# Making the rotary heads of a grouped-query attention inside the attention instead of in a stage of their own

**Profile.** How to read it: one execution, slowest core, us unless ns; L and a number is a source line. 1 busy time by engine, 2 the same in 40 slices (tenths; PEclk the granted TensorE clock), 3 DMA queues, 4 the chain that set the end, 5 groups by cost and what they waited for, 6 DMA issues and landing times. The chain is left out here.

```text
span 3100.2 us, 37802 instructions
## 1 busy us (share of the span) xinstructions
PE 2530.4 (82%) x13622; PEld 975.4 (31%) x13622; DVE 2223.5 (72%) x3283; ACT 1368.9 (44%) x2211; POOL 647.5 (21%) x720
## 2 busy tenths in 40 slices
PE   3233999999999999999996495992459998389997
PEld 2221333333333333333332432220433333322232
DVE  7586999999999999998664345664456663456665
ACT  3111555555555555555554244452324445323332
POOL 1276433343333333320000200001002221100000
PEclk8555999999999999999998597896679999699999
DMA  3132111111111111110000000000000000000001
GB/s 110 33 103 84 54 50 50 47 52 45 53 45 55 45 52 45 52 28 1 1 1 1 5 1 1 1 1 4 0 0 1 2 1 1 1 16 1 1 1 28
DMA packets 50448, 83.27 MB, mean 27 GB/s; under 512 B 23216, under 2 KB 33456, under 8 KB 50272
## 3 DMA queue, kind: packets, MB, share of 16 engines
q0 software_dynamic: 24576, 67.14, 7.6%
q1 hardware_dynamic: 25696, 13.83, 1.7%
HBM read 78.11 MB, written 2.10 MB: 26 GB/s over the span
## 5 line engine op out<-in xcount | busy, mean ns | idle before, releaser
L1667 ACT ACTIVATE l0a_ex<-l0a_p_s 128x512 f32<-128x512 f32 x1024 | 555.9, 595 | 595.7 <-PE l0a_p_s L1531 592.8
L1828 DVE TENSOR_REDUCE l0a_down<-l0a_p_m 128x1 f32<-128x1024 f32 x512 | 624.8, 1220 | 139.0 <-PE l0a_p_m L1514 138.3
L1454 POOL DMA_INDIRECT tkd_patch<-pixels,tk_I_all x512 | 508.1, 992 | 714.8 <-DVE tkd_half L1738 573.0
L1543 PE MATMUL l0a_p_z<-l0a_ex,l0a_V_two 128*64 128x512 f32 x2048 | 553.5, 619 | 0.2 <-ACT l0a_ex L1667 0.2
L1531 PE MATMUL l0a_p_s<-l0a_q_full,l0a_K_two 64*128 64x512 f32 x2048 | 527.1, 593 | 10.1 <-ACT l0a_ex L1667 10.1
L1031 DVE TENSOR_REDUCE q1a_part<-q1a_p_r 128x4 f32<-128x512 f32 x288 | 180.1, 685 | 88.2 <-PE q1a_p_r L890 57.7
L994 ACT ACTIVATE q1a_ex<-q1a_p_s 128x1024 f32<-128x1024 f32 (+1 forms) x192 | 145.5, 808 | 182.7 <-PE q1a_p_s L937 182.6
L1514 PE MATMUL l0a_p_m<-l0a_K_bf,l0a_q_bf 64*128 64x512 bf16 x1024 | 203.0, 393 | 25.9 <-DVE l0a_down L1828 25.9
L2192 PE MATMUL m1e_p_a<-m_X_all,m1e_w_in 64*128 64x512 f32 x352 | 198.8, 645 | 17.9 <-DVE m1e_spread L2275 16.6
L2265 ACT ACTIVATE m1e_act_h<-m1e_p_a 128x512 f32<-128x512 f32 x176 | 105.1, 597 | 238.0 <-PE m1e_p_b L2192 238.0
L1531 PEld LDWEIGHTS l0a_p_s<-l0a_q_full,l0a_K_two 64*128 64x128 f32 x2048 | 198.4, 191 | 35.9 <-ACT l0a_ex L1667 20.8
(11 more groups left out here) (428 smaller groups left out, 3542.0 us busy)
## 6 DMA issues: line engine op xcount, KB each, us to landing
tks_patch<-patches SPq DMA_DIRECT2D x8, 1024.0 KB, 5.4
tkd_patch<-pixels,tk_I_all POOLq DMA_INDIRECT x512, 2.8
l0a_q_full<-l0a_shift SPq DMA_DIRECT2D x128, 4.0 KB
out_tokens<-g_hid SPq DMA_DIRECT2D x1, 2048.0 KB, 11.1
m1e_w_in<-w SPq DMA_DIRECT2D x2, 340.0 KB
q_Q_all<-q1a_shift SPq DMA_DIRECT2D x32, 4.0 KB
m1e_w<-w SPq DMA_DIRECT2D x1, 320.0 KB
l1a_q_full<-l1a_shift SPq DMA_DIRECT2D x16, 4.0 KB
```

The lines of the kernel that those rows point to most:

```text
L1454: nc.gpsimd.indirect_dma_start(out=patch[r][:, n, :], out_offset=None, in_=d["pixels"], in_offset=bass.IndirectOffsetOnAxis(ap=I_all[:, ta ...
L1543: nc.tensor.matmul(p_z[e * C:(e + 1) * C, :], V_two[:, b % 2, t, :], ex[:, (2 * u + e) % RE, :], start=(t == 0), stop=(t == T - 1)).then_i ...
L1667: nc.scalar.activation(ex[:, c % RE], p_s[c % 3][:], ACT.Exp).then_inc(exp_done, 1)
L1828: reduce(down[i % 2][:, t:t + 1], p_m[:], AX.X, ALU.max, negate=True).then_inc(m_taken, 1)
```

**Old kernel.**

| what | value |
|---|---|
| time, median of 3 | 3111.61 us (3110.62 to 3112.26) |
| profiled execution | 3101.93 us, its span 3100.2 us |
| TensorE (PE) busy | 2530.4 us, 82% |
| VectorE (DVE) busy | 2223.5 us, 72% |
| ScalarE (ACT) busy | 1368.9 us, 44% |
| GpSimd (POOL) busy | 647.5 us, 21% |
| first normalise begins | 2117.62 us |
| loads of the rotary stage issued | 2165.84 us |
| attention's first instruction | 2293.01 us |
| first scores of the attention | 2325.04 us |

**Reference program.**

```python
h = _rmsnorm(x, ln1_w)
q = (h @ wq.T).reshape(Bx, Tx, NH, HD).transpose(0, 2, 1, 3)
k = (h @ wk.T).reshape(Bx, Tx, NKV, HD).transpose(0, 2, 1, 3)
v = (h @ wv.T).reshape(Bx, Tx, NKV, HD).transpose(0, 2, 1, 3)
q = q * cos + _rotate_half(q) * sin
k = k * cos + _rotate_half(k) * sin
k = jnp.repeat(k, NREP, axis=1)
v = jnp.repeat(v, NREP, axis=1)
scores = jnp.einsum('bhtd,bhsd->bhts', q, k) / jnp.sqrt(jnp.float32(HD))
scores = jnp.where(causal[None, None], scores, jnp.float32(-1e+30))
att = jax.nn.softmax(scores, axis=-1)
y = jnp.einsum('bhts,bhsd->bhtd', att, v).transpose(0, 2, 1, 3).reshape(Bx, Tx, Cx)
x = x + y @ wo.T
```

**Patch.**

`rotary_heads` is deleted. Its work for a batch is cut into four steps, "x" (turn the tokens), "p" (project), "k" and "q" (turn the heads), which `grouped_attention` issues between its own units: batch 0 ahead of all row products, batches 1 and 2 partly between the first row products, and the others two batches ahead of their scores. The projection is done in float32 without a split, two 128-token tiles per transpose. The steps take their banks from the same three, in the fixed order; banks that ScalarE empties have a counter of their own. Queries and keys are kept for three batches instead of eight. The bfloat16 copy of the queries moves from VectorE to GpSimd. The mask is built and the buffers are cleared on GpSimd beside the two normalises, and the block between them is gone.

```diff
-def rotary_heads(nc, tag, xn, ident, ident_bf, wqkv, rope, V_all, Q_all, Q_bf, K_all):
...
-def grouped_attention(nc, tag, xs, ident, ident_bf, w_o, V_all, Q_all, Q_bf, K_all, K_four, masks):
+def grouped_attention(nc, tag, xs, xn, ident, ident_bf, wqkv, rope, w_out, V_all, q_n, k_n, K_four, mask):
...
+    FIRST = -AHEAD - 3
     NR = 3
+    NB = 3
...
         def number(*key):
             use[key] = len(use)
+            sem = r_copied if key[0] in ("x", "k", "q") else r_taken
+            taken.append((sem, sum(s is sem for s, _ in taken) + 1))
...
+        def rotary(n):
+            if n < FIRST + 3:
+                return [("x", 0), ("p", 0), ("kq", 0)][n - FIRST]
+            b, u = divmod(n, NU)
+            kind, b = {NU - 2: ("x", b + 3), NU - 1: ("p", b + 3), 0: ("k", b + 2), 4: ("q", b + 2)}.get(u, ("", 0))
+            return (kind, b) if 0 < b < B else ("", 0)
...
         @block.gpsimd
         def _(pool):
...
+            def cast(b):
+                need(pool, k_spread, NH * (b + 1) - 2)
+                taken_by_now(pool, "q", b, 1)
+                nc.gpsimd.tensor_copy(Q_bf[:, b % NB], Q_all[:, b % NB]).then_inc(q_cast, 1)
...
                 if u == 5 and b + 2 < B:
                     need(pool, cleared, 2 * diagonals(n))
                     spread(b + 2, range(NH))
+                    cast(b + 2)
...
         @block.tensor
         def _(pe):
             def bank(*key):
-                need(pe, r_taken, use[key] - NR + 1)
+                if use[key] >= NR:
+                    sem, count = taken[use[key] - NR]
+                    pe.wait_ge(sem, count)
                 return p_r[use[key] % NR]
+            def turn_x(b):
+                out = bank("x", b)
+                for j in range(T // 2):
+                    mm = nc.tensor.transpose(out[:, j * P:(j + 1) * P],
+                                             xn[:, b * T + 2 * j:b * T + 2 * j + 2, :].rearrange("p e c -> p (e c)"), ident[:])
+                mm.then_inc(r_made, 1)
+            def project(b):
+                out = [bank("p", b, r) for r in range(2)]
+                need(pe, w_scaled, 1)
+                taken_by_now(pe, "x", b)
+                for j in range(T // 2):
+                    for r in range(2):
+                        half = slice(r * C, (r + 1) * C)
+                        mm = nc.tensor.matmul(out[r][:, j * P:(j + 1) * P], x_T[half, j * P:(j + 1) * P], w_qkv[half],
+                                              start=True, stop=True)
+                        if j == T // 2 - 1:
+                            mm.then_inc(r_made, 1)
+            def turn_heads(kind, v, b, r):
+                out = bank(kind, b, r)
+                need(pe, rope_step, 12 * (b + 1))
+                for j in range(T // 2):
+                    mm = nc.tensor.transpose(out[:, j * P:(j + 1) * P],
+                                             v[:, r * (T // 2) + j].rearrange("p h d -> p (h d)"), ident[:])
+                mm.then_inc(r_made, 1)
...
                 if u == 9 and b + 1 < B:
                     turn_shift(b + 1)
+                make_heads(n)
...
         @block.scalar
         def _(act):
+            def keep_heads(n):
+                kind, b = rotary(n)
+                if kind == "x":
+                    if b > 0:
+                        need(act, r_made, use["p", b - 1, 1] + 1)
+                    copy_from(x_T[:], "x", b)
+                for one, v in (("k", K_all), ("q", Q_all)):
+                    if one in kind:
+                        for r in range(2):
+                            copy_from(v[:, b % NB, r * HS:(r + 1) * HS], one, b, r)
...
         @block.vector
         def _(dve):
+            def by_position(b, r):
+                step = 6 * (2 * b + r)
+                src = bank("p", b, r)[:].rearrange("p (t h d) -> p t h d", h=8, d=16)
+                cs = lambda k, lo, hi: tab[:, k, r:T:2, lo:hi].unsqueeze(2).broadcast_to([P, T // 2, 6, hi - lo])
+                need(dve, rope_step, step)
+                tt(t_cos[:], src[:, :, 0:6, :], cs(0, 0, 16), ALU.mult).then_inc(rope_step, 1)
+                tt(t_sin[:, :, :, 0:8], src[:, :, 0:6, 8:16], cs(1, 0, 8), ALU.mult).then_inc(rope_step, 1)
+                tt(t_sin[:, :, :, 8:16], src[:, :, 0:6, 0:8], cs(1, 8, 16), ALU.mult).then_inc(rope_step, 1)
+                nc.vector.tensor_copy(V_all[:, b * T + r:(b + 1) * T:2, :, 1:HD + 1], src[:, :, 6:8, :]).then_inc(r_taken, 1)
+                need(dve, rope_step, step + 3)
+                if b > 0 and r == 0:
+                    need(dve, r_made, use["q", b - 1, 1] + 1)
+                tt(q_n[:, r:T:2, :, 1:HD + 1], t_cos[:, :, 0:4], t_sin[:, :, 0:4], ALU.add).then_inc(rope_step, 1)
+                for e in range(2):
+                    tt(k_n[:, r:T:2, e:4:2, 1:HD + 1], t_cos[:, :, 4:6], t_sin[:, :, 4:6], ALU.add).then_inc(rope_step, 1)
...
-                with nc.Block() as block:
-                    @block.gpsimd
-                    def _(pool):
-                        nc.gpsimd.memset(masks_32[:], 0.0).then_inc(w_ready, 1)
...
-                        nc.gpsimd.memset(K_four[:], 0.0).then_inc(w_ready, 1)
-                        pool.wait_ge(w_ready, 5)
...
-                    normalise(nc, "q1v", xs, xn, rms=True, weight_row=ins["ln1"])
-                    rotary_heads(nc, "q1", xn, ident, ident_bf, ins["wqkv"], ins["rope"], V_all, Q_all, Q_bf, K_all)
...
+                normalise(nc, "n1", hid, xs, beside=begin)
+                normalise(nc, "q1v", xs, xn, rms=True, weight_row=ins["ln1"], beside=clear_keys)
+                grouped_attention(nc, "q1", xs, xn, ident, ident_bf, ins["wqkv"], ins["rope"], ins["woT"], V_all, q_n, k_n,
+                                  K_four, mask[:].rearrange("p h k -> p (h k)"))
```

More of the change, by code:

```diff
@@ L164, in attention_weights, with normalise @@
     return kept, 5 if biased else 3
-def normalise(nc, tag, x, out, rms=False, weight_row=None, bias_row=None, one=False):
+def normalise(nc, tag, x, out, rms=False, weight_row=None, bias_row=None, one=False, beside=None):
     HT = NT // 2
@@ L246, in _ @@
                 pool.wait_ge(ready, 2)
+            if beside is not None:
+                beside(pool)
 def channel_major(nc, tag, ident, V_all, K_all, K_bf):
@@ L571, in _ @@
             need(dve, h_done, 2 * N)
-def rotary_heads(nc, tag, xn, ident, ident_bf, wqkv, rope, V_all, Q_all, Q_bf, K_all):
[L579 to L614, removed]
-        @block.gpsimd
-        def _(pool):
[L618 to L726, removed]
-                                              start=(q == 0), stop=(q == 2))
-                mm.then_inc(projected, 1)
-            def turn_qk(b):
-                wait(pe, rope_step, 6 * b + 6)
-                wait(pe, q_kept, b)
-                wait(pe, k_kept, b)
-                for t in range(T):
-                    nc.tensor.transpose(p_k[:, t * P:(t + 1) * P], k_n[:, t].rearrange("p h d -> p (h d)"), ident[:])
-                    mm = nc.tensor.transpose(p_q[:, t * P:(t + 1) * P], q_n[:, t].rearrange("p h d -> p (h d)"), ident[:])
-                mm.then_inc(qk_turned, 1)
-            pe.wait_ge(w_split, 7)
-            turn_x(0)
-            project(0)
-            with pe.Fori(0, B - 1) as b:
-                turn_qk(b)
-                turn_x(b + 1)
-                project(b + 1)
-            turn_qk(B - 1)
@@ L778, in grouped_attention @@
         m = Scope(nc, ctx, tag + "a")
+        Q_all = m.sb("Q_all", [P, NB, S])
+        Q_bf = m.sb("Q_bf", [P, NB, S], BF16)
+        K_all = m.sb("K_all", [P, NB, S])
+        w_qkv = m.sb("w_qkv", [P, P])
+        w_o = m.sb("w_o", [C, C])
+        tab = m.sb("tab", [P, 2, T, 16])
+        x_T = m.sb("x_T", [P, HS])
+        t_cos, t_sin = m.sb("t_cos", [P, T // 2, 6, 16]), m.sb("t_sin", [P, T // 2, 6, 16])
         part = m.sb("part", [P, 2, NH, T, T])
@@ L796, in grouped_attention @@
          r_taken,
+         r_copied,
+         loaded,
+         w_scaled,
+         rope_step,
+         q_cast,
          joined,
@@ L803, in grouped_attention @@
          cleared,
-         ) = (m.sem(n) for n in ("s_made", "exp_done", "pv_done", "z_kept", "r_made", "r_taken", "joined", "n_placed",
+         ) = (m.sem(n) for n in ("s_made", "exp_done", "pv_done", "z_kept", "r_made", "r_taken", "r_copied",
+                                 "loaded", "w_scaled", "rope_step", "q_cast", "joined", "n_placed",
                                  "inverted", "filled", "k_spread", "k_begun", "cleared"))
@@ L808, in grouped_attention, with taken_by_now, number_rotary @@
         use = {}
+        taken = []
         def number(*key):
             use[key] = len(use)
+            sem = r_copied if key[0] in ("x", "k", "q") else r_taken
+            taken.append((sem, sum(s is sem for s, _ in taken) + 1))
+        def taken_by_now(eng, *key):
+            sem, count = taken[use[key]]
+            eng.wait_ge(sem, count)
+        def rotary(n):
[4 more added lines that the diff above has]
```

(156 more changed lines are left out.)

**Effect.** Faster: a run takes 3.0% less time than it did.

The changed kernel takes 3014.0 us (median of 4, 3009.99 to 3023.5) against 3111.11 us before (median of 4): a ratio of 0.9696, 95% interval 0.9669 to 0.9724, or 97 us less. The profiled execution took 3023.5 us, its span 3021.8 us; it is the longest of the four. The two profiles are therefore 78.4 us apart (3100.2 to 3021.8) and not 97.

The account below looks back on a forecast made before the run. Bounds: a chain of dependent steps ahead of the attention, TensorE inside it. 119 off the path, less 46 in the loop and 8 in the prologue, gave 65 us; allowing smaller stalls, 3040 us, range 3015 to 3065.

Parts of the forecast that it names:

- 119 us off the path ahead of the attention: Ahead of the attention: removing the mask block (10 us) and all but one batch's making (109 us) saves 119 us.
- 23 were estimated: One batch still made ahead: loads and scaling 7, projection 4, rotary halves 5, turns and copies 4, spread and cast 3 us.
- 46 us in its loop: Attention loop: about five and a half inserted batches at 8.3 us each give back 46 us.
- TensorE's own work: Attention loop: 20 transposes and 16 float32 projection records per batch add about 5.3 us to TensorE.
- 3 for stalls: Attention loop: VectorE's rotary step holding two of three shared banks and ScalarE's copies delaying exponentials cost 3 us per batch.
- The half batch: Attention loop: part of the about five and a half batches expected there, each batch priced at 8.3 us.
- 8 us more ahead of the first scores: Attention prologue: one and a half batches fall there, bound by VectorE, and add 8 us.
- smaller stalls: Whole sum: stalls may be smaller than estimated, so the forecast was put at 3040 us.
- The way to the other side: Attention loop: shared banks and in-order queues serialise inserted steps, over 20 us per batch, 3120 us; slower had chance 0.03.

**Why the prediction was right, and where its sum was off.**

**The main cause.** The kernel became 97 us faster mainly because the queries, keys and values of seven of eight batches are no longer made one after the other on the path ahead of the attention. From the first normalise before the attention to its first row product it took 178.25 us and takes 54.06, 124.2 us less. About 10 us of that are the mask block: the second normalise began 30.5 us after the first and begins 20.4 us after it, and with the block put back the way was 8.7 us longer. About 28 us go with the cheaper float32 projection: with it alone, in the old stage and with the loops written out, the way was 28.0 us shorter and the kernel took 3081.07 us. The remaining 86 us are the batches moved off the path and the stage boundary with them. This split depends on the order of counting. Counted the other way round, seven batches of 14.0 us are 98 us, and about 16 us are left for the cheaper making of the one batch that stays and for the stage boundary. Against this stand 34.5 us given back inside the attention.

Direction and mechanism came out as described. The gain was 97 us where 71 were forecast, and the median of 3014.0 us lies 1 us below the lower end of the range, 3015 to 3065.

**The prediction expected 119 us off the path ahead of the attention; it was 124.2.** The step was right. The one batch that is still made there needed 17.6 us from ready tokens to first row product where 23 were estimated: loads and scaling took 4.8 us instead of 7 and the projection 2.1 instead of 4.

**It expected the attention to give back 46 us in its loop; it gave back 27.6.** This is the step that was mis-sized: five and a half batches at 8.3 us each, 5.3 for TensorE's own work and 3 for stalls. (Its own prices, 3.3 us for 20 transposes and 2.2 for 16 records, add up to 5.5 and not 5.3.) The half batch cost nothing: the first period took 38.86 us with it and 39.38 before. Five batches fall fully in the loop, and each lengthened its period, the time from one batch to the next, by 5.7 us, from 39.37 to 45.10. With the heads of those batches left out the period was 39.27 us, so the inserted steps are all of it.

TensorE's own work was the term that was too large: 2.4 us, not 5.3. With VectorE's rotary products left out, a period at full clock (1.00, which is 2.4 GHz) took 41.35 us; with the heads left out too it took 38.92. At full clock the 36 inserted records take 4.0 us: 0.66 for the turn of the tokens, 1.16 for the projection, 2.18 for the turn of the heads. The projection was priced at 2.2 us, from the output projection, whose 8 records take 1.10 us. Its matmuls alternate between the two halves of the rows and write two banks. The Trainium skill, page "TensorEngine Tiling (Array Packing)", section "Theoretical Speedup", gives up to twice the speed for contractions of 64 or less by such row tiles. The trace goes the same way, with 0.07 us a record here against 0.14 for the output projection, which multiplies half as many columns in a record (64x64 against 64x128); that the tiles are the reason is not shown, as no run made the projection on one half of the rows.

Of the 4.0 us, about 1.5 fall into waits that were there before. The four transposes of the tokens, 0.66 us, fall into the wait for the DMA that places the maxima (1.82 us is left of 2.41). The projection stands ahead of eight score records that had waited for exponentials in their middle; they took 1.83 us before and take 0.93. TensorE's busy share of 95% had hidden both: the DMA wait lies in every batch at a fixed place, and the other counted as busy.

Of the 3 us for stalls, 2.2 are VectorE's rotary step. With its products left out, and TensorE's work unchanged, the period fell from 44.62 to 42.40 us at the same mean clock of 0.96. In each batch a row product waits 1.74 us until VectorE has read the second of two projection banks. The last 1.1 of the 5.7 us were not in the prediction: in every one of these periods TensorE's clock stood at 1.2 GHz for about 4 us, in one of them twice, where the kernel before had this in four of six; and one period had a longer DMA wait, 2.9 us. That these two parts come near the 3 us together is luck.

**It expected 8 us more ahead of the first scores; it was 6.9.** First row product to first scores took 29.17 us and takes 36.11.

**The sum.** 119 - 46 - 8 = 65 was forecast and stretched to 71 for smaller stalls; 124.2 - 27.6 - 6.9 = 90 us is what the stretches of the two traces show: 5 us more off the path, 18 less given back in the loop, 1 less ahead of the first scores. The timed medians differ by 97 us; where the last 7 come from is not shown. The way to the other side that was named, over 20 us for each batch in the loop, was far off at 5.7.

**What to carry to other kernels.**

Work in a serial stage of its own, where each engine waits for the next, can be worth spreading between the steps of a neighbouring stage even if that stage's main engine is 95% busy: here the 86 to 98 us that seven batches took on the path became 34.5 us inside the attention. Place the pieces where the busy engine already waits; a busy share does not show such places, so look for them in the timeline. A shared ring of buffers that is given out in order passed the slowest reader's time to the busy engine here, 1.74 us in each batch. A step that holds a buffer long could read it first and compute after; no run here tried that with the arithmetic in place.

**What the runs showed of the hardware that was not expected.**

TensorE's clock falls to the lower of its two levels, 1.2 GHz, for some microseconds after most of the DMA waits in the attention. In the changed kernel, TensorE was idle for 1.82 us before the scores at 2337.39, and soon after the windows show the lower level for most of 4 us (stretch, length, busy by engine, clock, DMA):

```profile
2335.00:2337.40 2.40, 0.58 (x5) 0.34 (x5) 0.70 (x2) 0.59 (x1) 0.00 (x0) 1.00 0.03 5
2337.40:2338.40 1.00, 1.00 (x8) 0.30 (x8) 0.00 (x0) 0.00 (x0) 0.00 (x0) 1.00 0.00 0
2338.40:2342.40 4.00, 3.81 (x35) 2.33 (x31) 1.92 (x4) 2.42 (x3) 0.81 (x2) 0.57 0.00 0
2342.40:2346.00 3.60, 1.86 (x12) 0.52 (x12) 3.50 (x12) 1.51 (x2) 0.86 (x2) 1.00 0.01 2
```

The projection in that stretch took 2.08 us; where the stretch had ended before it, the same 16 records took 1.16 us. All five long periods of the changed kernel have such a stretch after their DMA wait. In the kernel before, four of six such waits of 2.41 us were followed by one. With the rotary products of the late batches left out, three of five periods kept a clock of 1.00, after the same wait of 1.82 us. So the same idle time does not always bring the lower clock.

What one such stretch costs: 0.6 us in a batch without inserted steps (39.49 against 38.92 us, with the late heads left out), 1.05 us in one with them (42.40 against 41.35, with the rotary products left out). The longest periods have other reasons as well: that of 46.16 us in the changed kernel has a second stretch, that of 45.61 a DMA wait of 2.9 us, and that of 47.02 with the mask block put back a DMA wait of 3.2 us and about 7 us at the lower clock.

The clock also differs in the late block of 256 TensorE records, whose code is the same in all these kernels and which varies by 11 us between their profiles: 51.19 us at a mean clock of 0.70 before the change, 51.04 at 0.67 with the mask block put back, 59.04 at 0.57 with the late heads left out, 62.18 at 0.54 in the changed kernel. From the first to the last, TensorE's busy time in it goes from 24.11 to 35.73 us. Of the four timed executions of the changed kernel only the mean clock over the whole span is known, so how much of the spread of 13.5 us between them comes from this block stays open.
